# Stores of finished node rows issued by ScalarE, the border runs' completion inside the next stage, and a scalar sum with its weighting on ScalarE and grouped norm scalars

**Profiler page.** The page is one execution under the profiler, slowest core; times in us unless marked ns, Lnnn a source line. Parts: engine busy times, 40 slices in busy tenths (PEclk is TensorE's granted clock), DMA queues, the critical chain, the costliest instruction groups (busy, mean ns, idle before and its releaser), DMA issues. The chain is left out here.

```text
span 4035.7 us, 84849 instructions
## 1 busy us (share of the span) xinstructions
PE 3108.9 (77%) x20061; PEld 2706.7 (67%) x20061; DVE 3260.7 (81%) x12506; ACT 2104.4 (52%) x4932; POOL 2434.7 (60%) x2973
## 2 busy tenths in 40 slices
PE   2899999999788888779999459990006888677776
PEld 1899999999667777557777347770005666566665
DVE  4577788888677777578888889996668999888887
ACT  0344444444357777657777326664434666544444
POOL 1788788888365665377777113336762333477776
PEclk7999999999889999889999779995558999899999
DMA  1576655544345444355555148876767888777775
GB/s 55 96 120 121 123 122 123 123 123 123 92 153 183 181 179 177 145 152 167 170 170 166 48 138 253 254 241 201 228 185 212 272 265 270 235 212 220 228 232 175
DMA packets 566731, 699.58 MB, mean 173 GB/s; under 512 B 95170, under 2 KB 508570, under 8 KB 556252
## 3 DMA queue, kind: packets, MB, share of 16 engines
q1 hardware_dynamic: 431196, 519.83, 41.9%
q0 software_dynamic: 78592, 122.93, 14.1%
q10 hardware_dynamic: 56448, 51.41, 3.7%
HBM read 493.70 MB, written 257.72 MB: 186 GB/s over the span
## 5 line engine op out<-in xcount | busy, mean ns | idle before, releaser
L847 PE MATMUL bank<-mlp_x_high,w 128*128 128x256 f32 x1568 | 439.1, 280 | 0.0
L848 PE MATMUL bank<-mlp_x_low,w 128*128 128x256 f32 x1568 | 438.8, 280 | 0.0
L849 PE MATMUL bank<-mlp_x_high,w 128*128 128x256 f32 x1568 | 438.5, 280 | 0.0
L908 ACT CAST mlp_x_high<-bank 128x512 fp32r<-128x512 f32 x196 | 115.4, 589 | 574.3 <-PE bank L860 574.3
L1279 PE MATMUL bank<-w_res,main_xT 128*128 128x256 f32 x1560 | 404.4, 390 | 0.0
L1904 POOL TENSOR_TENSOR sc_res<-sc_rows,bl_all 128x256 f32<-128x256 f32 x196 | 150.7, 769 | 329.4 <-ACT sc_rows L668 329.4
L1725 POOL TENSOR_TENSOR gc_msg<-gc_h,score 128x256 f32<-128x256 f32 x196 | 121.2, 618 | 358.2 <-PE bank L1766 229.5
L2042 PE MATMUL bank<-w_gcn,gn_aggT 128*128 128x256 f32 x784 | 227.6, 415 | 111.2 <-DVE gn_y L2079 110.8
L1279 PEld LDWEIGHTS bank<-w_res,main_xT 128*128 128x128 f32 x1560 | 274.4, 196 | 47.7 <-issue 2.4
L847 PEld LDWEIGHTS bank<-mlp_x_high,w 128*128 128x128 f32 x1568 | 295.2, 188 | 0.0
L849 PEld LDWEIGHTS bank<-mlp_x_high,w 128*128 128x128 f32 x1568 | 294.6, 188 | 0.0
(11 more groups left out here) (460 smaller groups left out, 11835.9 us busy)
## 6 DMA issues: line engine op xcount, KB each, us to landing
main_xin<-x SPq DMA_DIRECT2D x39, 1280.0 KB
out<-main_y SPq DMA_DIRECT2D x39, 1280.0 KB
x_src<-mlp_xs SPq DMA_DIRECT2D x196, 128.0 KB
state<-mlp_rows SPq DMA_DIRECT2D x196, 128.0 KB
gs_xs<-x_src SPq DMA_DIRECT2D x196, 128.0 KB
h_src<-gs_h SPq DMA_DIRECT2D x196, 128.0 KB
gc_h<-h_src SPq DMA_DIRECT2D x196, 128.0 KB
gc_own<-state SPq DMA_DIRECT2D x196, 128.0 KB, 3.2
```

What stands on the lines that cost most here:

```text
L847: pe.matmul(out_ap, high, x_high[:, q, c, :], start=c == 0, stop=False)
L848: pe.matmul(out_ap, high, x_low[:, q, c, :], start=False, stop=False)
L849: ins = pe.matmul(out_ap, low, x_high[:, q, c, :], start=False, stop=c == 2 * FC - 1)
```

**Starting point.**

| what | value |
|---|---|
| time, median of 3 runs | 4034.43 us (4033.83 to 4039.66) |
| profiled execution: time, span | 4037.59 us, 4035.7 us |
| busy over the whole span | PE 77%, DVE 81%, ACT 52%, POOL 60% |
| nodes without edges, 1115 to 1700 us (585 us): busy us | PE 501.6, DVE 432.2, ACT 425.7, POOL 338.2; DMA share 0.47, clock 0.95 |
| scalar sum, 3100 to 3400 us (300 us, 136 tiles): busy us | PE 241.1, DVE 299.6, ACT 187.1, POOL 104.8; DMA share 0.88, clock 1.00 |

**Task.**

```python
# L0: an MLP for every edge, mean over the edges of a destination
h = relu(concat(x[dst], x[src] - x[dst]) @ W1 + b1)
out = segment_sum(h @ W2 + b2, dst) / (deg + 1e-08)
x = layernorm(x + out)
# L1: attention with 8 heads; x = layernorm(x + L1(...))
# L2: attention with one head
h = x @ Wv + bv
msg = h[src] * attn[:, None]
x = layernorm(x + segment_sum(msg, dst))
# L3: graph convolution with self loops, then a linear layer; x = layernorm(x + L3(...))
```

**Modification.** It has three parts. First, in `untouched_nodes` the stores of finished pieces are issued by ScalarE instead of SyncE, one step later than before and at the end of that step; SyncE issues only loads there. Second, the completion of the border runs moves out of the end of `edge_mlp` into a helper, `border_runs`, whose instructions are interleaved at fixed steps (0 to 30) with those of `untouched_nodes`. Third, in `scalar_sum` the selection is no longer multiplied by the attention weight; ScalarE multiplies the edge rows by it instead (`xw`), and the scalars of the layer norm are made for seven tiles at a time, with two halves of `y` and rows 19 instead of 12 steps behind.

```diff
@@ -91,6 +91,9 @@
         step(tiles // unroll + u // unroll, u % unroll)
 
 
+Beside = namedtuple("Beside", "sync pool act tensor vector end")
+
+
 def wait(eng, sem, value):
     if not (isinstance(value, int) and value <= 0):
         eng.wait_ge(sem, value)
@@ -202,7 +205,7 @@
         weights(nc, d, m, sb)
         structure(nc, d, m, ctx)
         edge_mlp(nc, d, m)
-        untouched_nodes(nc, d, m, out, P, 0, 2, PLAIN_COLS // 2, 3 * BATCH, BATCH, GROUP)
+        untouched_nodes(nc, d, m, out, P, 0, 2, PLAIN_COLS // 2, 3 * BATCH, BATCH, GROUP, border_runs)
         untouched_nodes(nc, d, m, out, TAIL, P * PLAIN_COLS, 1, 1, 1, 1, 1)
         gat_scores(nc, d, m)
...
@@ -792,22 +792,11 @@
                         hold(pool, s.dst_in[k.slot], 16 * (k.turn + 1))
                         hold(pool, s.y_done, k.t - (2 * RING - 1))
                         pool.tensor_tensor(res[:, k.half, k.slot, :], xd[:, k.slot, :], m.b2[:], ALU.add).then_inc(s.res_done, 1)
-                for b in range(BLOCKS):
-                    pool.indirect_dma_start(edge_x[:, b, :], None, d.x,
-                                            bass.IndirectOffsetOnAxis(ap=m.edge_rows[:, b, 1:2], axis=0))\
-                        .then_inc(s.edge_dst_in, 16)
                 run_steps(pool, step, 1, LONG)
                 for slot in range(RING):
                     pool.wait_ge(s.map_out[slot], 16 * (TILES // RING))
                 for slot in range(RING):
                     pool.wait_ge(s.state_out[slot], 16 * (TILES // RING))
-                pool.wait_ge(s.edge_rows_done, 2)
-                for b in range(BLOCKS):
-                    pool.indirect_dma_start(m.state[1], bass.IndirectOffsetOnAxis(ap=m.edge_to[:, b:b + 1], axis=0),
-                                            edge_x[:, b, :], None, bounds_check=EPAD - 1, oob_is_err=False)\
-                        .then_inc(s.edge_put, 16)
-                pool.wait_ge(s.edge_put, 32)
-
             @block.sync
             def _(sp):
                 def step(g, u):
@@ -829,8 +818,6 @@
                 run_steps(sp, step, 20, LONG)
                 for half in range(2):
                     sp.wait_ge(s.edge_out[half], 32 * (TILES // UNROLL))
-                for r in range(2):
-                    sp.dma_start(edge_y[:, r, :, :], m.edge_y[r].rearrange("(b r) f -> r b f", b=BLOCKS)).then_inc(s.edge_in, 16)
                 for slot in range(RING):
                     sp.wait_ge(s.src_out[slot], 16 * (TILES // RING))
                     sp.wait_ge(s.state_out[slot], 16 * (TILES // RING))
@@ -889,13 +876,6 @@
                         hidden(k, 2).then_inc(s.hid_b, 1)
                 run_steps(pe, step, 7, LONG)
 
-                pe.wait_ge(s.edge_gap_done, 1)
-                for b in range(BLOCKS):
-                    for c in range(BLOCKS):
-                        ins = pe.matmul(p_tr[0][0:ROWS, b * FEAT:(b + 1) * FEAT], m.edge_before[:, c, b * ROWS:(b + 1) * ROWS],
-                                        edge_x[:, c, :], start=c == 0, stop=c == BLOCKS - 1)
-                ins.then_inc(s.edge_sum, 1)
-
             @block.scalar
             def _(act):
                 def step(g, u):
...
@@ -924,10 +904,6 @@
                         wait(act, s.state_out[k.slot], 16 * k.turn)
                         group_rows(act, s, v, rows[:, k.slot, :], y[:, k.half, k.slot, :], k)
                 run_steps(act, step, 19, LONG)
-                for b in range(BLOCKS):
-                    act.wait_ge(s.edge_ask, b + 1)
-                    act.activation(e.root[:, b, :], e.mv[:, b, 1:2], ACT.Sqrt, bias=m.eps[0:ROWS]).then_inc(s.edge_root, 1)
-
             @block.vector
             def _(dve):
                 def step(g, u):
@@ -983,24 +959,90 @@
                         group_var(dve, s, v, last)
                 run_steps(dve, step, 11, LONG)
 
-                link = Chain(dve, s.edge_chain)
-                dve.wait_ge(s.edge_dst_in, 32)
-                link(dve.tensor_tensor(edge_x[:], edge_x[:], m.b2[0:ROWS].unsqueeze(1).to_broadcast([ROWS, BLOCKS, FEAT]), ALU.add))
-                dve.wait_ge(s.edge_in, 32)
-                link(dve.tensor_tensor(edge_x[:], edge_y[:, 1, :, :], edge_x[:], ALU.subtract))
-                dve.sem_inc(s.edge_gap_done, 1)
-                dve.wait_ge(s.edge_sum, 1)
-                link(dve.tensor_tensor(edge_y[:, 0, :, :], edge_y[:, 0, :, :],
-                                       p_tr[0][0:ROWS, :].rearrange("r (b f) -> r b f", b=BLOCKS), ALU.add))
+
+
+def border_runs(nc, d, m, ctx):
+
+
+    own, s = phase(nc, "border", ["y_in", "dst_in", "chain", "gap_done", "sum_done", "taken", "ask", "root_done", "rows_done", "put"])
+    ctx.enter_context(own)
+
+    def sb(name, shape, dt=F32):
+        return ctx.enter_context(nc.sbuf_tensor("border_" + name, shape, dt))
+    x, y = sb("x", [ROWS, BLOCKS, FEAT]), sb("y", [ROWS, 2, BLOCKS, FEAT])
+    e = norm_space(sb, ROWS, BLOCKS)
+    p_sum = m.bank[7]
+
+    def sync(sp):
+        def step(j):
+            if j == 1:
+                for r in range(2):
+                    sp.dma_start(y[:, r, :, :], m.edge_y[r].rearrange("(b r) f -> r b f", b=BLOCKS)).then_inc(s.y_in, 16)
+        return step
+
+    def pool(eng):
+        def step(j):
+            if j == 0:
                 for b in range(BLOCKS):
-                    link(dve.bn_stats(e.stats[:, b, :], edge_y[:, 0, b, :]))
-                    dve.bn_aggr(e.mv[:, b, :], e.stats[:, b, :]).then_inc(s.edge_ask, 1)
+                    eng.indirect_dma_start(x[:, b, :], None, d.x,
+                                           bass.IndirectOffsetOnAxis(ap=m.edge_rows[:, b, 1:2], axis=0)).then_inc(s.dst_in, 16)
+            if j == 30:
+                eng.wait_ge(s.rows_done, 2)
                 for b in range(BLOCKS):
-                    dve.wait_ge(s.edge_root, b + 1)
+                    eng.indirect_dma_start(m.state[1], bass.IndirectOffsetOnAxis(ap=m.edge_to[:, b:b + 1], axis=0),
+                                           x[:, b, :], None, bounds_check=EPAD - 1, oob_is_err=False).then_inc(s.put, 16)
+        return step
+
+    def end(eng):
+        eng.wait_ge(s.put, 32)
+
+    def tensor(pe):
+        def step(j):
+            if j == 9:
+                pe.wait_ge(s.gap_done, 1)
+                for b in range(BLOCKS):
+                    for c in range(BLOCKS):
+                        ins = pe.matmul(p_sum[0:ROWS, b * FEAT:(b + 1) * FEAT], m.edge_before[:, c, b * ROWS:(b + 1) * ROWS],
+                                        x[:, c, :], start=c == 0, stop=c == BLOCKS - 1)
+                ins.then_inc(s.sum_done, 1)
+            if j == 17:
+                pe.wait_ge(s.taken, 1)
+        return step
+
+    def act(eng):
+        def step(j):
+            if j == 12:
+                for b in range(BLOCKS):
+                    eng.wait_ge(s.ask, b + 1)
+                    eng.activation(e.root[:, b, :], e.mv[:, b, 1:2], ACT.Sqrt, bias=m.eps[0:ROWS]).then_inc(s.root_done, 1)
+        return step
+
+    def vector(dve):
+        link = Chain(dve, s.chain)
+
+        def step(j):
+            if j == 8:
+                dve.wait_ge(s.dst_in, 32)
+                link(dve.tensor_tensor(x[:], x[:], m.b2[0:ROWS].unsqueeze(1).to_broadcast([ROWS, BLOCKS, FEAT]), ALU.add))
+                dve.wait_ge(s.y_in, 32)
+                link(dve.tensor_tensor(x[:], y[:, 1, :, :], x[:], ALU.subtract))
+                dve.sem_inc(s.gap_done, 1)
+            if j == 10:
+                dve.wait_ge(s.sum_done, 1)
+                link(dve.tensor_tensor(y[:, 0, :, :], y[:, 0, :, :], p_sum[0:ROWS, :].rearrange("r (b f) -> r b f", b=BLOCKS), ALU.add))
+                dve.sem_inc(s.taken, 1)
+                for b in range(BLOCKS):
+                    link(dve.bn_stats(e.stats[:, b, :], y[:, 0, b, :]))
+                    dve.bn_aggr(e.mv[:, b, :], e.stats[:, b, :]).then_inc(s.ask, 1)
+            if j == 14:
+                for b in range(BLOCKS):
+                    dve.wait_ge(s.root_done, b + 1)
                     link(dve.reciprocal(e.rstd[:, b, :], e.root[:, b, :]))
                     link(dve.scalar_tensor_tensor(e.shift[:, b, :], e.mv[:, b, 0:1], -1.0, e.rstd[:, b, :], ALU.mult, ALU.mult))
-                    dve.tensor_scalar(edge_x[:, b, :], edge_y[:, 0, b, :], e.rstd[:, b, :], e.shift[:, b, :], ALU.mult, ALU.add)\
-                        .then_inc(s.edge_rows_done, 1)
+                    dve.tensor_scalar(x[:, b, :], y[:, 0, b, :], e.rstd[:, b, :], e.shift[:, b, :], ALU.mult, ALU.add)\
+                        .then_inc(s.rows_done, 1)
+        return step
+    return Beside(sync, pool, act, tensor, vector, end)
 
 
 def affine_scalars(s, m, n, base, mean, var, cov, root, out, tmp):
@@ -1053,7 +1095,7 @@
         self.eng.nop(nofuse=True)
 
 
-def untouched_nodes(nc, d, m, out, n, first, width, units, unroll, batch, group):
+def untouched_nodes(nc, d, m, out, n, first, width, units, unroll, batch, group, start=None):
 
     main = units > 1
```

(111 more changed lines are left out.)

**Estimate beforehand.** It took loads behind stores, then TensorE, to bound the stage of nodes without edges, and full VectorE, with DMAs near 2.0 us a tile, the scalar sum. -58 - 15.5 + 3 - 26 = -96.5 us: 3938 us, range 3895 to 3995.

**Outcome.** New time over old: 0.9651, so faster.

The kernel takes 3893.77 us (median of 4 runs, 3890.8 to 3897.09) against 4034.13 us before (median of 4 runs): ratio 0.9651, 95% interval 0.964 to 0.9663, 140 us faster. The profiled execution has a span of 3891.6 us.

A forecast was written before the change was run, and what follows sets the result against it.

The forecast's parts named there:

- The direction: Whole kernel: faster with chance 0.93, the same 0.02, slower 0.05.
- The loads: Stage of nodes without edges: loads no longer wait behind stores, 1.5 us gained for each of 39 pieces, -58 us.
- the border work among them: Stage of nodes without edges: border work placed inside it costs some 3 us in the filling of the pipeline.
- the next limit: Stage of nodes without edges: TensorE, busy 501.6 of 585 us, leaves the loads at most 83 us to give back.
- ScalarE's own waits: Stage of nodes without edges: store at most 5.5 us against about 3.5 us available; 0.5 to 2 us wait a piece.
- The border runs: Between edge-row reads and the next stage's first load: 20.0 us of border work standing alone, -15.5 us.
- The 4.5 us: Border work before the next stage's first load: about 4.5 us of the 20.0 us, landing and clearing, stays.
- The scalar sum: Scalar sum, VectorE full at 2.2 us a tile: 0.17 us gained for 196 tiles, less 7 us tail, -26 us.
- The tail: End of the scalar sum: the longer tail costs 7 us.
- A DMA share of 0.88: Scalar sum: the DMA share, 0.88 already, bounds a tile near 2.0 us.
- The wait beside the addition: Scalar sum: selection takes 0.75 us beside GpSimd's addition, 0.34 us early; the wait may move to another operation.
- The strongest way to a slower kernel: Store and load overlap, ScalarE waits 5 us a buffer, pieces take 16 us, selection's wait kept: 4055 us.

The follow-up runs named there:

- shorter load: The kernel after with the scalar sum's load of the node rows (`own`) cut to 32 of 128 partitions: 3893.89 us, 0.9648 of the kernel before.

**Why the prediction was right in two parts and missed the third.**

The prediction was 3938 us (3895 to 3995 us); the kernel took 3893.8 us, 1.2 us below the range. The direction and two of the three terms held, and one term was mis-sized. 140 us were gained where 96.5 us were forecast, and 41 of the 44 us between lie in the scalar sum with its tail.

**The main cause of the outcome** is twofold. In the scalar sum, VectorE's comparisons no longer wait for GpSimd's addition in every tile: first to last `y` fell from 429.5 to 354.6 us, and 63 of these 75 us are that wait. In the stage of nodes without edges the loads no longer stand behind the stores: first load to last store fell from 589.6 to 532.8 us. The border work's place gave 14.8 us.

**The loads (forecast -58 us for 39 pieces, +3 us for the border work among them; measured -56.7 us together).** Before, VectorE waited 93 us in 400 for loads, 3.4 us each, because SyncE waited for finished rows and a load stood behind that wait. With the stores on SyncE again in the kernel after, the stage took 591.1 us and the waits were back (87.7 us in 400); a load went out 25 us after its buffer had been read. With the stores on ScalarE the stage took 532.8 us. So the cause is shown. The gain is less than the wait: these two runs differ by 58.3 us, 1.5 us of 3.5 us for each of 39 pieces, since TensorE, which the prediction named as the next limit, is then busy 381 of 400 us. The size of this term came out right, but in part by luck: the 1.5 us were taken from the wait less something for ScalarE's own waits, and those did not come. ScalarE was expected to wait 0.5 to 2 us a piece for its own stores; it waited 0.3 us in 400. The prediction gave it 3.5 us of its own work until it fills the buffer again; in the trace it is some 5 us from the store's issue. The clock has a part as well: TensorE's mean granted clock was 0.97 of full speed (2.4 GHz) before (1200 to 1600 us) and 0.99 after (1120 to 1520 us), and it was busy 503.8 us in the stage before and 487.5 us after for the same work. So up to 16 of the 57 us may come from there, an estimate from these two figures; no run took it alone. The page "DMA: Bandwidth & Descriptors" of the Trainium skill, section "Issuing engines are not separate DMA queues", says that issuing from several engines saves only the time of the issue. The trace does not agree in this case: the same bytes are moved, and what was gained is the wait for rows in SyncE's own order, ahead of the next issue, and not an issue of 0.34 us.

**The border runs (forecast -15.5 us, measured -14.8 us).** This was read off as a stretch in which only the small chain ran, 20 us from its reads to the next load, and it fell out as read. The 4.5 us that it left for landing and clearing are 5.3 us after (SyncE's last store of `edge_mlp` goes out by 1080.8 us, the first load at 1086.1 us). No run took it alone; the two traces show it, and so does the kernel after with the stores back on SyncE, in which the stretch from the last `y` to the first load is 12.7 us, as against 27.2 us before.

**The scalar sum (forecast -33 us for 196 tiles and +7 us of tail, measured -74.9 us and +8.2 us).** The tail was right. The gain of a tile was put at 0.17 us and was 0.38 us (74.9 / 195). Two steps failed here:

- *A DMA share of 0.88 was taken as a bound near 2.0 us a tile.* It is none. The kernel before with only GpSimd's addition shortened ran 1.82 us a tile at 326 GB/s, where it had 266 GB/s at the share of 0.88; and with 17% fewer bytes to move in this stage, the kernel after took the same 3893.9 us, its share down from 1.01 to 0.89. The share counts the time that packets took, not what they carried. The Trainium skill, on the page "Perfetto Trace Analysis", section "Identifying the Most-Contended Engine", calls the occupancy of the 16 DMA engines misleading and has the DMAs judged by how much of the memory's bandwidth they use. The traces agree: a share of 1.00 at 321 GB/s, 1.02 at 333 GB/s.
- *The wait beside the addition was seen, but expected to stay or to move; no term was put for it.* VectorE builds the selection, a 128x128 comparison, for every tile; it took 0.34 us alone and 0.75 us beside GpSimd's addition. The reading was right, and it was also right that dropping the weight is worth little: with the weight moved to ScalarE alone the kernel took 0.9993 (0.9984 to 1.0003) of the time before. What was missed is what made the wait come in every tile. ScalarE's rows followed the scalars that VectorE made once a tile, the addition followed the rows, and so it started at the same place of VectorE's cycle, in 83 of 91 tiles during the comparison just ahead of the selection. With the scalars made for seven tiles at once, ScalarE makes seven rows without waiting for VectorE, and the additions start during many different instructions of VectorE. What the wait was worth shows a shorter addition, 16 of 256 columns: it took 74.8 us off the stretch in the kernel before (429.5 to 354.7 us, every selection at most 0.348 us, the scalars still tile by tile), but only 11.8 us in the kernel after (354.6 to 342.8 us). So the change removed 63 us of wait and gave some 12 us in other ways. Grouping alone brought the stretch from 429.5 to 370.2 us; about 32 of these 59 us are in the two comparisons, and most of the rest probably in the fewer small instructions, which was put at 0.1 us a tile and would be 0.14 us (27 / 196). The page "SBUF — State Buffer" of the Trainium skill, section "Who interferes with whom", states that VectorE's `tensor_scalar`, the operation of both comparisons, can enter a mode in which it and GpSimd take turns at a shared pair of ports, that the later one blocks until the first is done, and that the order of issue decides who waits. The trace agrees: 0.27 us free, 0.76 us when started 0.05 us behind an addition of 0.72 us.

**The strongest way to a slower kernel** was put at ScalarE waiting 5 us a piece for its stores, with 16 us a piece and 4055 us in all. One us more for each of 39 pieces and 12.5 us less for the border work would make 4061 us; where the other 6 us were to come from was not said. ScalarE waited 0.3 us in 400.

Moving the weight to ScalarE is worth something once the scalars are grouped: 370.2 us without it, 354.6 us with it. Why it gives 15.6 us there, and 2 us without grouping, was not taken apart. Two things go into it. The selection is about 0.06 us shorter without its weight where nothing is beside it (medians 0.275 and 0.337 us), and the comparisons wait in fewer tiles: over 0.45 us are 31 of 105 selections and 29 of 104 of the other comparison with grouping alone, and 6 and 22 of some 153 with both. In the kernel with the scalars tile by tile the shorter selection vanishes in the wait for the same end of the addition.

**What to carry to other kernels.**

An instruction that is twice as long in the middle of a stage as at its start may be waiting for a neighbour: look for what ends with it, and ask what ties the two together in time. A wait that comes in every tile can be made rare by untying the phases (here scalars made for several tiles at once) without making either instruction cheaper. To learn what such a wait is worth, shorten the neighbour alone, in the kernel before and in the kernel after: two kernels of equal time can owe it to different things. A DMA share near 1 is no bound by itself; judge by the GB/s that other stretches reach, and issue loads from an engine whose order holds no wait for finished results.

**What the hardware showed that was not expected.**

- The DMA share read 0.88 at 266 GB/s (before) and 1.02 at 333 GB/s (after, short addition). Between 1.01 at 322 GB/s (after) and 0.89 at 272 GB/s (after, shorter load) the kernel's time did not differ.
- A small `tensor_tensor` of VectorE with both inputs in SBUF waits beside GpSimd's addition too: `sc_gsquare`, 128x7, had a mean of 0.428 us in the kernel after (3000 to 3280 us) and 0.185 us there with the short addition.
- A store of 1280 KB had landed some 5 us after ScalarE issued it. The store issued at 1320.80 us let ScalarE fill its buffer again at 1325.88 us, after a wait of 0.29 us:

```profile
1320.80 0.34 ACTq L1304 DMA_DIRECT2D out<-main_y  x1
...
1325.88 0.58 ACT L1279 COPY main_y<-bank 128x512 f32<-128x512 f32 x1 [0.29 <-DMA out<-main_y]
```
